# A recurrent first phase: values two scan steps ahead, sums and outputs dealt anew

## What was changed

The terms come in the order decay, value, key, receptance, gate. In the first half DVE adds x to the mixes of the last four terms and PE does so for decay; in the second half POOL adds x for decay, value and key, and PE for the last two. Values are spread two scan steps ahead instead of one, across the border of the halves; the second half's front is dealt anew between the steps, and the runs of three products with zeros between the steps of the second half go. Sums and outputs stand at other places in PE's order; the plain sums of the second half are copied on ACT ahead of the logarithm of the first; the second half's output gets a bank of its own, that of the even values. The first weights load is cut into 160 and 640 columns. The diff, cut:

```diff
-    W_FIRST = 800
+    W_FIRST, W_LORAS = 160, 800
...
-    DECAY1, DECAY2, KEY, VALUE, RECEPT, GATE, PROD = range(7)
-    PROD_OF_TERM = (DECAY1, KEY, VALUE, RECEPT, GATE)
-    BY_ACT, BY_DVE = 4, 2
+    DECAY1, DECAY2, VALUE, KEY, RECEPT, GATE, PROD = range(7)
+    TERM_OF_SLOT = (0, 2, 1, 3, 4)
+    PROD_OF_SLOT = (DECAY1, VALUE, KEY, RECEPT, GATE)
+    HIDDEN_TAKEN, DECAY_TAKEN, KEY_TAKEN, VALUE_TAKEN, RECEPT_TAKEN = range(1, 6)
+    BY_ACT, BY_DVE = 5, 2
+    LED = 3
+    BY_POOL = 3
...
+        ps_out = [ps_s, ps_v[0]]
...
-            def project(b, f):
-                n = PROD_OF_TERM[f]
-                start, width = ((W_DECAY1, 64), (W_K, P), (W_V, P), (W_R, P), (W_G, P))[f]
+            def project(b, slot):
+                n = PROD_OF_SLOT[slot]
+                start, width = ((W_DECAY1, 64), (W_V, P), (W_K, P), (W_R, P), (W_G, P))[slot]
                 out = bank(b, n)[0:width, 0:HT]
-                if b:
+                first = b == 0 and slot == 0
+                if first:
                     mm(out, w[:, start:start + width], xT[:, cols(b, 1)], start=True, stop=False)
-                    pe.wait_ge(mixed_ready, b * 5 + f + 1)
+                    pe.wait_ge(mixed_ready, 1)
+                elif b == 0:
+                    pe.wait_ge(whole_by_dve, slot)
+                elif slot < BY_POOL:
+                    pe.wait_ge(whole_by_pool, slot + 1)
                 else:
-                    pe.wait_ge(whole_ready, f + 1)
-                mm(out, w[:, start:start + width], mixed[:, b, f, :], start=(b == 0), stop=True).then_inc(prod_done, 1)
+                    first = True
+                    mm(out, w[:, start:start + width], xT[:, cols(b, 1)], start=True, stop=False)
+                    pe.wait_ge(mixed_ready, 5 + slot + 1)
+                mm(out, w[:, start:start + width], mixed[:, b, slot, :], start=not first, stop=True).then_inc(prod_done, 1)
...
-            def spread_v(b, n):
+            def spread_v(b, n, zeros=0):
...
+                keep_busy(nc, ps_v[n % 2], quiet, zeros)
...
                    stop=True).then_inc(variance_done, 1)
-            def output(b):
+            def open_output(b):
+                if b:
+                    pe.wait_ge(kv_ready, 2 * J - 1)
+                else:
+                    pe.wait_ge(state_ready, J)
+                mm(ps_out[b][:, 0:HT], ident[:], x[:, cols(b)], start=True, stop=False)
+            def add_gate_beta(b):
                 pe.wait_ge(gate_beta_ready, b + 1)
-                if b:
-                    pe.wait_ge(x_kept, b)
-                mm(ps_s[:, 0:HT], ident[:], x[:, cols(b)], start=True, stop=False)
-                for source in (gate_beta, z):
-                    if source is z:
-                        pe.wait_ge(z_ready, b + 1)
-                    for t in range(HTC):
-                        last = mm(ps_s[:, t * P:(t + 1) * P], source[:, b, t * P:(t + 1) * P], w[:, W_O:W_O + P],
-                                  start=False, stop=(source is z and t == HTC - 1))
+                for t in range(HTC):
+                    mm(ps_out[b][:, t * P:(t + 1) * P], gate_beta[:, b, t * P:(t + 1) * P], w[:, W_O:W_O + P],
+                       start=False, stop=False)
+            def close_output(b):
+                pe.wait_ge(z_ready, b + 1)
+                for t in range(HTC):
+                    last = mm(ps_out[b][:, t * P:(t + 1) * P], z[:, b, t * P:(t + 1) * P], w[:, W_O:W_O + P],
+                              start=False, stop=(t == HTC - 1))
                 last.then_inc(output_done, 1)
-            def front(b, slot):
-                if slot < 5:
-                    term(b, slot)
+            def front_of_first(slot):
+                term(0, slot)
                 if slot == 2:
-                    decay_second(b)
+                    decay_second(0)
                 if slot:
-                    project(b, slot - 1)
-            def chunk(b):
-                if b:
-                    spread_v(b, 0)
-                for n in range(SLOTS):
-                    if n + 1 < J and (b or n):
-                        spread_v(b, n + 1)
-                    if b == 0 and n < FRONT_SLOTS:
-                        front(1, n)
-                    if b == 0 and n == 6:
-                        sums_wait()
-                        sum_ruk(0)
-                        sum_four(0, 0)
-                    if b == 0 and n == 7:
-                        pe.wait_ge(mixed_ready, 2 * 5)
-                        keep_busy(nc, ps_m[0], quiet, 2)
-                    if b and n == 0:
-                        pe.wait_ge(state_ready, J)
-                    if b and n == 1:
-                        sum_ruk(1)
-                        sum_four(0, 1)
-                    if b and n == 2:
-                        centre(0)
-                    if b and n == 3:
-                        add_bonus(0)
-                    if b and n == 4:
-                        variance(0)
-                    if b and n == 6:
-                        sum_four(1, 0)
-                    if b and n < 7:
-                        keep_busy(nc, ps_s, quiet, 3)
-            def sums_wait():
+                    project(0, slot - 1)
+            def spread_step(m, zeros=0):
+                spread_v(m // J, m % J, zeros)
+            def steps_of_second_front():
+                term(1, 0)
+                spread_step(LED + 1)
+                term(1, 1)
+                spread_step(LED + 2)
+                term(1, 2)
+                spread_step(LED + 3)
+                project(1, 0)
+                term(1, 3)
+                spread_step(LED + 4)
+                decay_second(1)
+                project(1, 1)
+                term(1, 4)
+                project(1, 2)
+                spread_step(J, zeros=1)
+                project(1, 3)
+                spread_step(J + 1, zeros=1)
+                project(1, 4)
+                spread_step(J + 2, zeros=1)
+            def steps_of_sums():
                 pe.wait_ge(loads.sums_landed, 16)
+                sum_four(0, 0)
+                spread_step(J + 3, zeros=1)
+                open_output(0)
+                spread_step(J + 4)
+                sum_ruk(0)
+                spread_step(J + 5)
+                sum_ruk(1)
+                sum_four(0, 1)
+                spread_step(J + 6)
+                add_gate_beta(0)
+                centre(0)
+                spread_step(J + 7)
+                add_bonus(0)
+                sum_four(1, 0)
+                variance(0)
+                centre(1)
+                add_bonus(1)
+                for n in range(4, J):
+                    sum_value(n)
             pe.wait_ge(rows.started, 1)
             keep_busy(nc, ps_v[0], quiet, 14)
@@ -577,32 +617,30 @@
             turn(0)
             turn(1)
             keep_busy(nc, ps_v[0], quiet, 4)
+            pe.wait_ge(loads.first_landed, 16)
+            loras(0)
             pe.wait_ge(loads.loras_landed, 16)
-            loras(0)
-            for slot in range(FRONT_SLOTS):
+            for slot in range(4):
                 if slot == 1:
                     pe.wait_ge(loads.weights_landed, 16)
-                front(0, slot)
-                if slot == 4:
-                    spread_v(0, 0)
-                    spread_v(0, 1)
-                    loras(1)
-            chunk(0)
-            chunk(1)
-            centre(1)
-            add_bonus(1)
-            for n in (4, 5):
-                sum_value(n)
-            output(0)
-            for n in (6, 7):
-                sum_value(n)
-            pe.wait_ge(kv_ready, 2 * J)
-            keep_busy(nc, ps_v[0], quiet, 2)
+                front_of_first(slot)
+            term(0, 4)
+            spread_v(0, 0)
+            spread_v(0, 1)
+            project(0, 3)
+            loras(1)
+            spread_v(0, 2)
+            spread_v(0, 3)
+            project(0, 4)
+            steps_of_second_front()
+            steps_of_sums()
+            close_output(0)
             variance(1)
-            keep_busy(nc, ps_v[0], quiet, 2)
-            output(1)
-            keep_busy(nc, ps_v[0], quiet, 12)
+            open_output(1)
+            add_gate_beta(1)
+            keep_busy(nc, ps_y, quiet, 1)
+            close_output(1)
+            keep_busy(nc, ps_y, quiet, 12)
...
@@ -626,14 +664,15 @@
                 if slot == 2:
                     done(DECAY2)
                     fn(exp_w[:, b, :], p(DECAY2), ACT.Exp, bias=col[:, DECAY:DECAY + 1]).then_inc(act_free, 1)
-                    act.wait_ge(act_free, b * BY_ACT + 2)
+                    act.wait_ge(act_free, b * BY_ACT + DECAY_TAKEN)
                     fn(decay[b], exp_w[:, b, :], ACT.Exp, scale=-1.0).then_inc(decay_ready, 1)
+                    done(VALUE)
+                    fn(v_high[:, b, :], p(VALUE), ACT.Copy).then_inc(v_rounded, 1)
+                if slot == 3:
                     done(KEY)
                     fn(key[:, b, :], p(KEY), ACT.Copy).then_inc(act_free, 1)
```

(173 more changed lines are left out.)

## The program it belongs to

```python
xx  = shifted(x) - x;  xxx = x + xx * time_maa_x
m   = tanh(xxx @ time_maa_w1), five groups of 32;  m_f = group_f @ time_maa_w2[f]
x_f = x + xx * (time_maa_f + m_f)          # f = decay, key, value, receptance, gate
r, k, v = xr @ W_r, xk @ W_k, xv @ W_v;  g = silu(xg @ W_g)
w   = exp(-exp(time_decay + tanh(xw @ time_decay_w1) @ time_decay_w2))
# per head of 8 channels, over time t:
y_t = r_t @ (S + u * k_t v_t^T);  S = S * w_t + k_t v_t^T
out = x + (groupnorm(y) * ln_gamma + ln_beta) * g @ W_o
```

## Baseline

| what | before |
|---|---|
| median time of 3 runs (lowest to highest) | 210.66 us (210.6 to 211.53) |
| the profiled execution's own time | 211.14 us |
| its span on the profiled core, the slowest | 209.1 us |
| spans of the 8 cores | 193.7 to 209.1 us |
| PE busy, share of the span | 194.1 us, 93% |
| DVE busy, share of the span | 115.0 us, 55% |
| ACT busy, share of the span | 76.1 us, 36% |
| POOL busy, share of the span | 36.2 us, 17% |

### Its profile

The page is one execution under the profiler, slowest core; times in us unless marked ns, Lnnn a source line. Parts: engine busy times, 40 slices in busy tenths (PEclk is TensorE's granted clock), DMA queues, the critical chain, the costliest instruction groups (busy, mean ns, idle before and its releaser), DMA issues. The chain is left out here.

```text
span 209.1 us, 3151 instructions; the slowest of 8 cores (193.7 to 209.1 us)
## 1 busy us (share of the span) xinstructions
PE 194.1 (93%) x1199; PEld 119.9 (57%) x1199; DVE 115.0 (55%) x324; ACT 76.1 (36%) x118; POOL 36.2 (17%) x56
## 2 busy tenths in 40 slices
PE   7888998999799999889999799999799998999994
PEld 2353564457389899343454345444334455899994
DVE  4656778684563434847757967676301254532244
ACT  2233356123334224059640054545433521513210
POOL 1111559341310000221000012231303120000000
PEclk9999999999999999998888888888678888888888
DMA  4998000000000000000000000000000000000001
GB/s 80 261 326 289 9 0 0 0 0 3 0 0 0 6 0 0 0 2 3 0 0 0 0 3 0 3 2 0 3 0 0 3 0 0 0 3 0 0 0 50
DMA packets 2606, 5.48 MB, mean 26 GB/s; under 512 B 800, under 2 KB 1568, under 8 KB 2336
## 3 DMA queue, kind: packets, MB, share of 16 engines
q1 hardware_dynamic: 2592, 5.29, 8.7%
HBM read 5.02 MB, written 0.26 MB: 25 GB/s over the span
## 5 line engine op out<-in xcount | busy, mean ns | idle before, releaser
L1218 ACT ACTIVATE attn_probs<-attn_ps_b 128x1024 f32<-128x1024 f32 (+1 forms) x24 | 20.7, 880 | 33.0 <-PE attn_ps_b L1048 32.9
L1647 DVE SCALAR_TENSOR_TENSOR x_rows<-moe_ps_y,moe_gate,x_rows 128x128 f32<-128x128 f32 x58 | 16.3, 345 | 28.2 <-PE moe_ps_y L1544 28.2
L1544 PEld LDWEIGHTS moe_ps_y<-experts_in_w,moe_hidden 128*128 128x128 f32 x232 | 30.4, 207 | 1.1
L1544 PE MATMUL moe_ps_y<-experts_in_w,moe_hidden 128*128 128x128 f32 x232 | 30.4, 291 | 0.0
L1578 ACT ACTIVATE moe_hidden<-moe_ps_h 128x1024 f32<-128x1024 f32 x16 | 16.3, 1021 | 28.9 <-PE moe_ps_h L1534 28.9
L1320 DVE TENSOR_REDUCE attn_maxima<-attn_ps_a 128x2 f32<-128x768 f32 (+6 forms) x23 | 21.3, 946 | 9.9 <-PE attn_ps_a L1037 9.9
L1048 PE MATMUL attn_ps_b<-attn_with_max,attn_keys 32*128 32x512 f32 (+3 forms) x128 | 23.8, 540 | 1.3 <-ACT attn_probs L1218 1.3
L1037 PE MATMUL attn_ps_a<-attn_keys,attn_queries 32*128 32x512 f32 (+3 forms) x104 | 21.4, 557 | 0.7 <-DVE attn_with_max L1326 0.7
L1297 POOL TENSOR_SCALAR_AFFINE_SELECT attn_probs<-attn_probs 128x512 f32<-128x512 f32 x16 | 10.0, 635 | 56.4 <-ACT attn_probs L1218 56.4
L1529 PE MATMUL moe_ps_h<-moe_x_high,experts_w_high 128*128 128x512 f32 x32 | 14.6, 455 | 1.0 <-DVE moe_x_high L1652 1.0
L701 POOL TENSOR_TENSOR rwkv_rs<-rwkv_recept,rwkv_state 128x256 f32<-128x256 f32 x15 | 10.6, 708 | 19.2 <-DVE rwkv_state L779 19.1
(11 more groups left out here) (256 smaller groups left out, 303.6 us busy)
## 6 DMA issues: line engine op xcount, KB each, us to landing
experts_in_w<-in_w SPq DMA_DIRECT2D x2, 1024.0 KB, 11.2
sums_in_centred<-in_centred_sums SPq DMA_DIRECT2D x1, 512.0 KB, 8.1
mixing_in_w<-in_rwkv_weights SPq DMA_DIRECT2D x1, 416.0 KB, 6.6
mixing_in_w<-in_rwkv_weights SPq DMA_DIRECT2D x1, 400.0 KB, 5.2
attention_in_w<-in_attn_weights SPq DMA_DIRECT2D x1, 384.0 KB, 12.6
attention_in_consts<-in_attn_consts SPq DMA_DIRECT2D x1, 320.0 KB, 12.4
x_rows<-in_x SPq DMA_DIRECT2D x2, 128.0 KB, 2.4
mixing_in_spread<-in_selections SPq DMA_DIRECT2D x1, 256.0 KB, 7.1
```

Of the source, the lines that this page charges most:

```text
L1218: fn(probs[:, g % BUFFERS, 2 * pair:2 * pair + 2, at:at + width], banks(("scores", n))[:, :, 0:width], ACT.Exp, scale=SCALE).then_inc(exp_ ...
L1544: last = mm(output_of(e, t), hidden[:, e % DEEP, of_hidden], w2[:, (e * HC + k) * C:(e * HC + k + 1) * C], start=(k == 0), stop=(k == HC - 1))
L1647: stt(x[:, cols], output_of(e, t), gate[:, e, t:t + 1], x[:, cols], ALU.mult, ALU.add).then_inc(added, 1)
```

## Forecast, written ahead of the run

The first phase's path was taken to run through DVE's scan steps and, between them, PE's order. Start 2 us plus waits 5 us, zero behind the scans, made 7 us off: 203.6 us, range 200.3 to 207.6 us.

## Measured

Run time went down by 3.5%.

The changed kernel takes 203.18 us (203.06 to 203.42, 4 executions) against 210.63 us (210.35 to 211.53, 4 executions): ratio 0.9653, 95% interval 0.963 to 0.9677, so 7.45 us less. In every kernel here some cores are granted a clock of about 0.81 from roughly 90 us on, and the slowest core, which sets the time, was one of these in nearly every execution (the exceptions that matter are told at the end); in the first phase the cores whose timelines are shown ran at 1.00.

What follows compares the result with a forecast made beforehand.

Steps and rivals of the forecast that it cites:

- Start: First phase, before the scans: value ahead of key and the subtraction moved up bring the first multiplication about 2 us sooner.
- Waits: First phase, DVE's sixteen multiplications by the key: 5 of the 6.2 us spent waiting for spread values should go.
- DVE's work between the steps: First phase, between DVE's scan steps: this work was to stay as it was.
- The stretch behind the scans: From last state product to the experts' first cast, 47.3 to 57.12 us: 9.8 us, its change counted as zero.
- The lower clock: Experts and attention: if the granted 0.81 sets in at a fixed time, some tenths of a us more are saved.
- The strongest other way: Denser PE granted 0.81 some 45 us sooner: costs 8.5 us against 7 saved, giving 212.2 us; chance of slower overall 0.07.

## Looking back

### Why the prediction was right, and which step of it failed

The forecast was 203.6 us, from 2 us by an earlier start, 5 us by waits of DVE's multiplications for spread values, and nothing behind the scans. Measured: 203.18 us against 210.63.

The main cause is that PE has less to do ahead of the value spreads that the recurrence waits for. By the traces 5.23 of the 7.48 us gained at the experts' first cast lie in the steps of the first half (16.41 to 11.18 us), 1.38 us in an earlier first multiplication, 0.72 us in the steps of the second half and 0.15 us behind them. Between the second value spread and the ninth, PE's order became 5.5 us shorter (15.74 to 10.21 us): three products that add x went to POOL, and two more, with the last projections, the sums and two products with zeros, left this stretch, most of them for the second half's steps.

The second half had room for them because its products with zeros went. Taking only these out of the kernel before shortened the second half's steps from 12.74 to 10.02 us, left the first half's at 16.41, and gave 207.80 us (3.2 us less; the experts' first cast 3.6 us earlier). Putting 18 of the 21 back into the changed kernel lengthened the second half's steps from 12.02 to 16.11 us and gave 206.92 us (3.7 us more). Giving the three additions of x that POOL has taken over back to PE cost 1.24 us. Spreading the values two steps ahead, alone, gave 211.01 us against 211.01: nothing. The new order of the second half's front and of the sums was not run by itself; its part is read from the traces.

- Start. The prediction took the first multiplication to come 2 us sooner. It came 1.38 us sooner on the profiled cores (18.15 to 16.77 us), 1.8 us in the mean of the eight cores. Value ahead of key and the subtraction moved up did this by the trace; no run put them back alone.
- Waits: the step that failed. The prediction took 5 of the 6.2 us of waits to go, and 4.7 went, so the size was right. It laid them to the lead, the zeros and the additions together, and it took the chain as DVE's work, which stays, plus the waits of the multiplications, so that such a wait removed is time gained. The run with only the lead moved refutes that. There these waits fell from 6.2 to 2.7 us and the experts' first cast did not come nearer to the first multiplication (39.01 us against 38.97), because PE was busy for 13.00 of 13.00 us from 34 to 47 us with the same products in another order. In the first half's steps the waits came back at other instructions: three mixes waited 2.06 us for PE where they had not waited, and the gate's product 2.33 us for ACT in place of 1.55. The path ran through PE's queue, and a wait taken from one of DVE's instructions turned into time only as far as PE's order became shorter too.
- What the lead (two steps ahead in place of one) is worth depends on the rest. In the kernel before without zeros it brought the cast 0.2 us nearer; in the changed kernel, where no mix waits for PE with either lead, going back to one step moved it 1.97 us away, on a core at full clock. Shares of the single parts therefore don't add up to 7.45 us, and no single number for the lead is to be had from these runs.
- Not reckoned, or taken as unchanged: DVE's work between the steps was to stay, and it grew. DVE's two waits for ACT ahead of the gate's product (1.10 and 0.45 us) went too; the gate's mix and its addition of x (1.10 us) moved in between the steps, and two products of the norm (0.65 us) moved out behind them. With the summed waits of the timelines (6.21 and 1.35 us) the sum closes: 1.38 + 4.86 + 1.55 - 1.10 + 0.65, and 0.15 us behind the scans, make 7.49 us, against 7.48 us at the cast. Start and waits alone give 6.24 us where the forecast had 7; items that it had at nothing bring the other 1.25 us, so that its sum came out so near is partly luck.
- The stretch behind the scans was taken as unchanged: 9.82 before, 9.67 us after. That is a balance, as the prediction said, and not a fixed length: with only the zeros out it took 8.81 us, with only the lead moved 10.69 us.
- The lower clock. The prediction left open whether the lower clock that PE is granted late in the program (0.81 of full speed) sets in at a fixed time, which would have saved some tenths more. It sets in with the work: on core 3 within 94 to 96 us before and by 88 to 90 us after; the attention layer's first products with zeros start at 94.5 us before and 87.0 us after on the profiled cores. Stretches of core 3, before and after:

```profile
94.00:96.00 2.00, 2.00 (x13) 0.98 (x13) 1.97 (x4) 1.98 (x3) 0.00 (x0) 0.91 0.00 0
96.00:98.00 2.00, 2.00 (x11) 0.40 (x10) 0.98 (x2) 1.92 (x4) 0.74 (x2) 0.81 0.00 0
```

```profile
86.00:88.00 2.00, 2.00 (x15) 1.26 (x13) 1.93 (x4) 1.98 (x4) 0.00 (x0) 1.00 0.00 0
88.00:90.00 2.00, 2.00 (x9) 0.56 (x7) 0.99 (x3) 1.96 (x4) 0.74 (x2) 0.83 0.00 0
```

- The strongest other way, 0.81 granted some 45 us sooner because PE is packed more densely, did not happen; it came about 7 us sooner, as the work did. Its price of 8.5 us was therefore not tested. More cores were cut: all eight in each of the four executions of the changed kernel, four of eight in the profiled execution of the kernel before. The time is the slowest core's in both.

### What to carry to other kernels

Idle time of one engine that ends with a second engine's product is gained back only if the second engine has less to do or room to spare; otherwise it comes back at the next instruction that needs that engine. Look first at how busy the releaser is in that stretch, here 13.00 of 13.00 us, and add up all waits of the waiting engine, not those of one instruction: with the value spreads moved forward alone the multiplications' waits fell by 3.5 us and all of DVE's by 0.6 us. Products that only keep an engine running cost time where that engine sets the pace: 21 of them held PE for some 5.2 us, and taking them out gave 3.2 us of 211. The room can be filled with work from a stretch that is too full, as here from the first half's steps. Buffering further ahead is to be tried together with that, not in place of it: alone it gave nothing here, on the shortened order about 2 us of the phase.

### What the runs showed of the hardware

The granted clock weighs more than the change. In one execution of the changed kernel with zeros put back, all eight cores had a mean clock of 0.999 to 1.000 and the time was 192.43 us, where the other four took 206.81 to 207.15 us with their slowest cores at 0.89: about 14.5 us for the clock. In the executions seen the cut goes by pairs of cores (0 and 1, 2 and 3, and so on). Cores of the kernel before with the lead alone (span, mean granted clock):

```profile
core 0: 208.8 us, clock 0.892
core 1: 208.8 us, clock 0.893
core 2: 193.9 us, clock 1.000
core 3: 195.6 us, clock 0.991
...
core 6: 201.4 us, clock 0.958
```

Core 6 of that run did something else. Busy time by stretch:

```profile
16.00:18.00 2.00, 1.37 (x7) 0.84 (x8) 1.38 (x4) 0.38 (x1) 0.00 (x0) 1.00 0.97 339
18.00:20.00 2.00, 2.00 (x5) 0.72 (x6) 1.11 (x3) 0.25 (x1) 0.73 (x1) 0.58 0.90 314
20.00:22.00 2.00, 2.00 (x5) 1.12 (x5) 0.42 (x1) 0.77 (x3) 0.00 (x0) 0.50 0.33 113
...
100.00:201.00 101.00, 91.70 (x762) 55.52 (x760) 59.81 (x134) 44.89 (x61) 12.16 (x20) 1.00 0.01 4
```

After a stretch in which PE was busy for 1.37 of 2.00 us, with a wait of 0.63 us in it, its clock fell to 0.50, the 1.2 GHz level (0.58 in the mean from 18 to 20 us); core 1 had the same products and the same wait of 0.63 us and kept 1.00. On core 6 the phase stretched, and the first cast came at 64.48 us, 7.6 us later than on core 1. From 38 us on the clock was 1.00, and it stayed there to the end, without the fall to 0.81: the span is 201.4 us against 208.8. In this execution a core that had been slow early ended sooner. The slowest profiled core of the changed kernel with one step of lead shows the same (0.50 within the first phase, cast at 64.13 us, 1.00 from 64 us on, span 201.0 us). Not every such case is like that: in one execution with the lead alone cores 0 and 1 had a mean clock of 0.857 and spans of 217.3 and 216.7 us (219.34 us in all), of which no trace was kept. In the kernel with one step of lead 12 of 48 cores, over six executions, had a mean of 0.924 or 0.973; in the changed kernel none of 32 was below 0.889 or above 0.896. Why a core falls early, and why it is spared later, was not tried.
